# Squares and the fp16 high half of q and k on ScalarE, the fp16 copy of the probabilities on VectorE, instead of GpSimd

## The chip, the cores and the metric

The kernel runs on one core of one Trainium2 chip. The metric is the device time of one execution in microseconds (us). The engines are called PE (TensorE), DVE (VectorE), ACT (ScalarE), POOL (GpSimd) and SP (SyncE, which here only issues transfers).

## What is computed

One transformer block with adaptive layer norm, on 8 batches of 512 tokens of width 128, in fp32:

```
h = layernorm(x) * (1 + ca) + sa              # per batch
x = x + ga * attention(h)                     # 16 heads of 64
h = layernorm(x) * (1 + cb) + sb
x = x + gb * ffn(h)                           # 16 routed experts of width 64, top 4, and a shared one

attention: x = rmsnorm(h); q, k, v = x@Wq, x@Wk, x@Wv
  q = q / |q| * (q_gamma + 1) * 8             # the norm of each head's 64 values; k the same
  sim = tanh(q k^T / 50) * 50 / 8
  out = softmax(sim) v;  return out @ Wo
```

## The kernel before, in words

Everything of one core is written out by hand, engine by engine. Each engine has its own program, a function `slot(b, h)` that is called for every batch b (from -1 to 9) and head h (0 to 15); the batches 2 to 5 are a hardware loop, the others are unrolled. Within a slot each engine works strictly in the order in which its program stands, and the engines are tied together by counting semaphores alone. With s = 16b + h, one slot does, each step for another head:

- **Projection.** PE multiplies tokens by the q and k weights of a group of four heads (128 tokens x 512 columns) into the bank M6, twelve heads ahead; ACT copies that to `qk` (L508, semaphore `qk_ev`). The squares `sq` of q and k (L427, POOL, eleven ahead) are summed per head by DVE into `ss` (L990, 32 sums a group). POOL multiplies k by the gammas (L431).
- **Norms.** In the slots 0, 4, 8, 12 (and 9, 13) DVE works out 1/|q| and 1/|k| of a group with some ten tiny steps (L916 to L924, the function `inverse_root`), each waiting for the one before, and copies them to `hn` (L1115). POOL multiplies `qk` by `hn` (L457, seven ahead).
- **Split in two fp16 halves.** `qks` holds the high half (L462, POOL) and the low half (L466, POOL: `qk` minus the high half). PE turns both halves by eight transposes (L647, five ahead) into M6, and ACT copies them to `QK` (L499).
- **Attention.** PE makes the scores of head h+1 (L613, L614), ACT tanh and exp in two halves each (L480, L489) in the buffer `pr`. POOL makes the fp16 copy `ph` of the probabilities (L438, 2048 elements a partition), DVE the low half `pl` = `pr` - `ph` (L1019), and PE multiplies both by the values, `Vh` and `Vl`. `pr`, `ph` and `pl` have two buffers each. The values of q, k, v need the bank M6 one after the other: transposes, q and k, v (ACT `Vh` L530, DVE `Vl` L1001), then the next head's transposes.
- **Feed-forward.** In the slots 6 to 14 the previous batch's experts are worked on, a tile a slot, all through the bank M7: gate and up of one half of the tokens (PE), tanh (ACT L572), two products (DVE L1047, L1053, `xh` and `hb`), the same for the other half, then the weights of the routing (PE L798, DVE `hj` L1015), and the transposes of the attention's output (PE L599, ACT L555) in every other slot.
- **The rest of a batch** lies in the slots 0 to 7: output projection (L762), residuals, the second layer norm, the routing (DVE, L1211 to L1277).

For the first 27 steps of the projection (the slots of batch -1 and nearly all of batch 0) the squares are already made by ACT, from PSUM (L513); from then on by POOL. The order in DVE's slot, which matters below: products of the first half, `ss`, small steps, products of the second half, `Vl`, `hj`, `pl`, reciprocal and `O_sb` (L1030, L1032: the attention's output of the head before, divided).

Of the kernel before, what the change touches and what calls it, by code (L numbers as in the profile page):

```python
# [29 lines left out]
ALU = mybir.AluOpType  # L30
# [6 lines left out]
NT = SEQ // P  # L37
HEADS = 16
# [18 lines left out]
SQUARES_ACT = HEADS + 11  # L57
# [9 lines left out]
def block_kernel(nc, x, wqkv, wo, wg, wu, wd, wr, gq, gk, nw, ebias, cT, wmod, out):  # L67
    ctx = ExitStack()
    with ctx:
# [6 lines left out]
        def sem(name):  # L76
            return ctx.enter_context(nc.semaphore(name))
# [250 lines left out]
        sq_d = sem("sq_d")  # L328
# [58 lines left out]
        with nc.Block() as block:  # L387
# [25 lines left out]
            def _(pool):  # L413
                def slot(b, h):
                    i, s = h % GH, HEADS * b + h
                    if live(b, h, 11):

                        par, g, t = ((h + 11) // GH) % 2, (h + 11) % HEADS // GH, (h + 11) % NT
                        a = s + 11
                        hold(pool, qk_ev, a + 1)  # L420
                        if first(b, 0) and a == 0:
                            pool.wait_ge(gam_rdy, 1)
                        if act_squares(b):
                            pool.wait_ge(sqa_d, a + 1)
                        else:
                            hold(pool, ss_rdy, a)
                            nc.gpsimd.tensor_tensor(sq[:], qk[:, par, t].rearrange("p r n -> p (r n)"),  # L427
                                                    qk[:, par, t].rearrange("p r n -> p (r n)"),
                                                    ALU.mult).then_inc(sq_d, 1)
                            pool.wait_ge(sq_d, a + 1 - SQUARES_ACT)  # L430
                        nc.gpsimd.tensor_tensor(qk[:, par, t, 1], qk[:, par, t, 1], gam[:, GW * g:GW * g + GW],  # L431
                                                ALU.mult).then_inc(kg_d, 1)
                    if live(b, h):

                        hold(pool, exp_d, 2 * s + 2)
                        if not isinstance(b, int) or s >= 2:
                            hold(pool, o_ps, s - 1)
                        nc.gpsimd.tensor_scalar(ph[:, h % 2].rearrange("p a q -> p (a q)"),  # L438
                                                pr[:, h % 2].rearrange("p a q -> p (a q)"),
                                                1.0, 0.0, ALU.mult, ALU.add).then_inc(phi_d, 1)  # L440
# [10 lines left out]
                    if live(b, h, 7):  # L451

                        par, t, a = ((h + 7) // GH) % 2, (h + 7) % NT, s + 7
                        pool.wait_ge(hn_rdy, (GROUPS * b + (h + 7) // GH) + 1)
                        pool.wait_ge(kg_d, a + 1)
                        v = qk[:, par, t].rearrange("p r (h d) -> p (r h) d", d=DH)
                        nc.gpsimd.tensor_tensor(v, v, hn[:, t * 2 * GH:(t + 1) * 2 * GH].unsqueeze(2)  # L457
                                                .to_broadcast((P, 2 * GH, DH)), ALU.mult).then_inc(qn_d, 1)
                        hold(pool, qn_d, a + 1)
                        if live(b, h, 5):  # L460
                            hold(pool, t_ps, s + 5 + 1)
                        nc.gpsimd.tensor_scalar(qks[:, (h + 7) % 2, :, 0, :],  # L462
                                                qk[:, par, t].rearrange("p r (h d) -> p (r h) d", d=DH),
                                                1.0, 0.0, ALU.mult, ALU.add).then_inc(qhi_d, 1)
                        pool.wait_ge(qhi_d, a + 1)
                        nc.gpsimd.tensor_tensor(qks[:, (h + 7) % 2, :, 1, :],  # L466
                                                qk[:, par, t].rearrange("p r (h d) -> p (r h) d", d=DH),
                                                qks[:, (h + 7) % 2, :, 0, :], ALU.subtract).then_inc(qlo_rdy, 1)
# [3 lines left out]
            def _(act):  # L472
# [18 lines left out]
                def slot(b, h):  # L491
# [10 lines left out]
                    if live(b, h, 12):  # L502
# [7 lines left out]
                        if isinstance(b, int) and a < SQUARES_ACT:  # L510
                            if a:
                                act.wait_ge(ss_rdy, a)
                            nc.scalar.activation(sq[:], proj_banks(b)[0][:], ACT.Square).then_inc(sqa_d, 1)  # L513
# [9 lines left out]
                    tanh(b, h, 0)  # L523
                    if live(b, h, 8):
# [10 lines left out]
                    tanh(b, h, 1)  # L535
                    if h == 4 and batch(c):
# [48 lines left out]
            def _(pe):  # L585
# [47 lines left out]
                def slot(b, h):  # L633
# [38 lines left out]
                    if live(b, h, 12):  # L672
# [22 lines left out]
                    if live(b, h, 8):  # L695
# [188 lines left out]
            def _(dve):  # L884
# [71 lines left out]
                def slot(b, h):  # L956
# [26 lines left out]
                    if live(b, h, 11):  # L983

                        par, t = ((h + 11) // GH) % 2, (h + 11) % NT
                        if act_squares(b):
                            dve.wait_ge(sqa_d, s + 11 + 1)
                        else:
                            dve.wait_ge(sq_d, s + 11 + 1 - SQUARES_ACT)
# [328 lines left out]
```

## Time and profile before

| | |
|---|---|
| median of 3 timed runs | 1417.48 us |
| lowest and highest | 1409.81 and 1418.35 us |
| span of the profiled execution, first to last instruction | 1408.9 us |
| busy: PE, DVE, ACT, POOL | 1053.4, 1156.9, 859.5, 990.1 us |
| mean granted clock of PE, as a share of full speed | 0.910 |

The profiled execution has no time of its own beside its span; the lowest timed run is 0.9 us above that span and the median 8.6 us. Busy time is the sum of the durations of an engine's instructions. An instruction that is held up while it runs, for a port or for its data, still counts as busy, so the same instruction can have durations that differ by a factor of ten, and the shortest of them is what it needs by itself. A slot is measured from the end of one `pl` step (L1019) to the end of the next.

### The profile page before, as it was taken

Reading aid. Unit: us, or ns where it says so; the run is one execution under the profiler, and the core shown is the slowest. Engines: PE = TensorE matmul, PEld = TensorE weight load, DVE = VectorE, ACT = ScalarE, POOL = GpSimd, SP = SyncE. Lnnn points to the kernel's source line nnn. Section 1 sums busy time; section 2 is a strip of 40 time slices with the busy share of each in tenths; the row PEclk is TensorE's granted clock in tenths of the full one; section 3 lists DMA queues with packets and bytes.
Section 4 is the critical chain, followed back from the end, with each engine's and each line's share of the span. In section 5 each row is a group of like instructions: output and inputs, shape, how many; then the busy total and the mean of one; then the engine's idle time right before and its main releaser. Section 6 shows DMA issues by size and latency. Waiting matters only on the chain. (4 is left out here: it accounts for less than half of the span.)

```text
span 1408.9 us, 29317 instructions
## 1 busy us (share of the span) xinstructions
PE 1053.4 (75%) x10662; PEld 745.3 (53%) x10662; DVE 1156.9 (82%) x2125; ACT 859.5 (61%) x1172; POOL 990.1 (70%) x773
## 2 busy tenths in 40 slices
PE   3567778578786887778786778868877688777867
PEld 2444455466555664556554565546645466455544
DVE  5877789998789878998879987998879888688656
ACT  1477886556765766667656667657655576566621
POOL 2687888758986778778777688867778667775210
PEclk9989999889998999999998999989988899889988
DMA  4010001000010001000010000100010000000000
GB/s 166 5 34 16 16 17 31 16 1 17 16 39 16 17 12 30 16 16 17 17 40 16 2 16 19 39 16 17 3 30 16 16 16 17 19 13 16 16 16 7
DMA packets 19675, 30.43 MB, mean 22 GB/s; under 512 B 2112, under 2 KB 14400, under 8 KB 19392
## 3 DMA queue, kind: packets, MB, share of 16 engines
q1 hardware_dynamic: 19520, 28.40, 7.3%
q8 instruction: 92, 1.51, 0.5%
q14 instruction: 63, 0.52, 0.1%
HBM read 9.52 MB, written 2.10 MB: 8 GB/s over the span
## 5 line engine op out<-in xcount | busy, mean ns | idle before, releaser
L438 POOL TENSOR_SCALAR ph<-pr 128x2048 f16<-128x2048 f32 x128 | 248.2, 1939 | 260.1 <-ACT pr L489 259.8
L1019 DVE TENSOR_TENSOR pl<-pr,ph 128x2048 f16<-128x2048 f32 x128 | 316.7, 2474 | 4.2 <-POOL ph L438 4.2
L489 ACT ACTIVATE pr<-pr 128x1024 f32<-128x1024 f32 x256 | 270.4, 1057 | 0.0
L480 ACT ACTIVATE pr<-S 128x1024 f32<-128x1024 f32 x256 | 261.3, 1024 | 4.5 <-DVE pl L1019 4.5
L628 PE MATMUL O<-Vh,ph 128*128 128x65 f16 x2048 | 224.0, 203 | 3.3 <-DVE O_sb L1032 3.3
L629 PE MATMUL O<-Vl,ph 128*128 128x64 f16 x2048 | 223.0, 201 | 0.0
L630 PE MATMUL O<-Vh,pl 128*128 128x65 f16 x2048 | 222.7, 202 | 0.0
L466 POOL TENSOR_TENSOR qks<-qk,qks 128x512 f16<-128x512 f32 x128 | 210.2, 1642 | 10.7
L613 PE MATMUL S<-QK 128*128 128x512 f16 x512 | 206.9, 404 | 1.7 <-DMA KS<-QK 1.7
L614 PE MATMUL S<-QK,KS 128*128 128x512 f16 x512 | 204.3, 399 | 0.0
L628 PEld LDWEIGHTS O<-Vh,ph 128*128 128x128 f16 x2048 | 199.9, 103 | 7.8 <-DVE pl L1019 4.3
L629 PEld LDWEIGHTS O<-Vl,ph 128*128 128x128 f16 x2048 | 201.3, 104 | 4.8 <-issue 1.4
L499 ACT ACTIVATE QK<-M 128x1024 f16<-128x1024 f16 x128 | 130.9, 1023 | 118.1 <-PE M L647 115.7
L630 PEld LDWEIGHTS O<-Vh,pl 128*128 128x128 f16 x2048 | 200.7, 103 | 0.0
L457 POOL TENSOR_TENSOR qk<-qk,hn 128x512 f32<-128x512 f32 x128 | 140.1, 1095 | 13.8 <-DVE hn L1115 13.3
L462 POOL TENSOR_SCALAR qks<-qk 128x512 f16<-128x512 f32 x128 | 130.3, 1018 | 25.3 <-POOL qk L457 19.4
L427 POOL TENSOR_TENSOR sq<-qk 128x512 f32<-128x512 f32 x101 | 135.9, 1345 | 9.8 <-DVE ss L990 9.8
L572 ACT ACTIVATE xh<-M 128x256 f32<-128x256 f32 x126 | 48.4, 384 | 150.8 <-PE M L592 145.5
L647 PE MATMUL M<-ident,qks 128*128 128x128 f16 x1024 | 83.8, 228 | 65.8 <-DVE Vl L1001 52.4
L990 DVE TENSOR_REDUCE ss<-sq 128x8 f32<-128x512 f32 x128 | 87.0, 680 | 55.0 <-POOL sq L427 52.4
L431 POOL TENSOR_TENSOR qk<-qk,gam 128x256 f32<-128x256 f32 x128 | 110.3, 862 | 22.5 <-ACT sq L513 7.4
L647 PEld LDWEIGHTS M<-ident,qks 128*128 128x128 f16 x1024 | 67.5, 103 | 85.9 <-issue 56.4
(202 smaller groups left out, 2475.4 us busy)
## 6 DMA issues: line engine op xcount, KB each, us to landing
KS<-QK SPq DMA_DIRECT2D x64, 256.0 KB, 3.6
x_in<-in_x SPq DMA_DIRECT2D x8, 256.0 KB, 2.9
x<-in_x SPq DMA_DIRECT2D x8, 256.0 KB, 3.5
out<-hb SPq DMA_DIRECT2D x8, 256.0 KB, 2.6
pr<-in_wqkv SPq DMA_DIRECT2D x1, 1536.0 KB, 7.0
OT<-in_wg SPq DMA_DIRECT2D x1, 576.0 KB, 10.9
OT<-in_wu SPq DMA_DIRECT2D x1, 576.0 KB, 11.8
wd_sb<-in_wd SPq DMA_DIRECT2D x1, 576.0 KB, 12.8
```

What stands on the lines that cost most here:

```text
L438: nc.gpsimd.tensor_scalar(ph[:, h % 2].rearrange("p a q -> p (a q)"), pr[:, h % 2].rearrange("p a q -> p (a q)"), 1.0, 0.0, ALU.mult, ALU. ...
L457: nc.gpsimd.tensor_tensor(v, v, hn[:, t * 2 * GH:(t + 1) * 2 * GH].unsqueeze(2) .to_broadcast((P, 2 * GH, DH)), ALU.mult).then_inc(qn_d, 1)
L466: nc.gpsimd.tensor_tensor(qks[:, (h + 7) % 2, :, 1, :], qk[:, par, t].rearrange("p r (h d) -> p (r h) d", d=DH), qks[:, (h + 7) % 2, :, 0, ...
L480: nc.scalar.activation(pr[:, k, 2 * u:2 * u + 2, :], S[u][:], ACT.Tanh, scale=QSCALE * QSCALE / SOFTCLAMP).then_inc(tanh_d, 1)
L489: nc.scalar.activation(half, half, ACT.Exp, scale=SOFTCLAMP * DH ** -0.5).then_inc(exp_d, 1)
L613: mm(S[u][:, a, :], QK[:, 1, r, ks], QK[:, 0, r, :], start=True, stop=False)
L614: last = mm(S[u][:, a, :], KS[:, r, ks], QK[:, 0, r, :], start=False, stop=True)
L628: mm(o, ph[:, k % 2, t, qs], Vh[:, t, k, :], start=(t == 0), stop=False)
L629: mm(o[:, 0:DH], ph[:, k % 2, t, qs], Vl[:, t, k, :], start=False, stop=False)
L630: last = mm(o, pl[:, k % 2, t, qs], Vh[:, t, k, :], start=False, stop=(t == NT - 1))
L647: last = nc.tensor.transpose(T16[:, n, :], qks[:, (h + 5) % 2, n].rearrange("p a d -> p (a d)"), ident16[:])
L1019: V.tensor_tensor(pl[:, h % 2], pr[:, h % 2], ph[:, h % 2], ALU.subtract).then_inc(plo_rdy, 1)
```

## The change

Three kinds of POOL instructions move. The squares are all made by ACT, from the copy in `qk`, twelve heads ahead and between the first tanh and `Vh`. The high half of `qks` is made by ACT, six heads ahead, behind the second tanh; the subtraction for the low half stays on POOL and moves from seven to six heads ahead. The copy `ph` is made by DVE, right in front of `pl`. PE no longer waits for the squares in the first 27 steps.

```
@@ GpSimd
-                        hold(pool, qk_ev, a + 1)
                         if first(b, 0) and a == 0:
                             pool.wait_ge(gam_rdy, 1)
-                        if act_squares(b):
-                            pool.wait_ge(sqa_d, a + 1)
-                        else:
-                            hold(pool, ss_rdy, a)
-                            nc.gpsimd.tensor_tensor(sq[:], qk[:, par, t].rearrange("p r n -> p (r n)"),
-                                                    qk[:, par, t].rearrange("p r n -> p (r n)"),
-                                                    ALU.mult).then_inc(sq_d, 1)
-                            pool.wait_ge(sq_d, a + 1 - SQUARES_ACT)
+                        hold(pool, sqa_d, a + 1)
                         nc.gpsimd.tensor_tensor(qk[:, par, t, 1], qk[:, par, t, 1], gam[:, GW * g:GW * g + GW],
                                                 ALU.mult).then_inc(kg_d, 1)
-                    if live(b, h):
-
-                        hold(pool, exp_d, 2 * s + 2)
-                        if not isinstance(b, int) or s >= 2:
-                            hold(pool, o_ps, s - 1)
-                        nc.gpsimd.tensor_scalar(ph[:, h % 2].rearrange("p a q -> p (a q)"),
-                                                pr[:, h % 2].rearrange("p a q -> p (a q)"),
-                                                1.0, 0.0, ALU.mult, ALU.add).then_inc(phi_d, 1)
...
-                        hold(pool, qn_d, a + 1)
-                        if live(b, h, 5):
-                            hold(pool, t_ps, s + 5 + 1)
-                        nc.gpsimd.tensor_scalar(qks[:, (h + 7) % 2, :, 0, :],
+                    if live(b, h, 6):
+
+                        par, t, a = ((h + 6) // GH) % 2, (h + 6) % NT, s + 6
+                        pool.wait_ge(qhi_d, a + 1)
+                        nc.gpsimd.tensor_tensor(qks[:, (h + 6) % 2, :, 1, :],
                                                 qk[:, par, t].rearrange("p r (h d) -> p (r h) d", d=DH),
...
@@ ScalarE, behind the first tanh
+                    if live(b, h, 12):
+
+                        par, a = ((h + 12) // GH) % 2, s + 12
+                        act.wait_ge(qk_ev, a + 1)
+                        if not isinstance(b, int) or a:
+                            act.wait_ge(ss_rdy, a)
+                        nc.scalar.activation(sq[:], qk[:, par, i].rearrange("p r n -> p (r n)"),
+                                             ACT.Square).then_inc(sqa_d, 1)
@@ ScalarE, behind the second tanh
+                    if live(b, h, 6):
+
+                        par, t, a = ((h + 6) // GH) % 2, (h + 6) % NT, s + 6
+                        act.wait_ge(qn_d, a + 1)
+                        if live(b, h, 4):
+                            act.wait_ge(t_ps, a - 1)
+                        nc.scalar.activation(qks[:, (h + 6) % 2, :, 0, :],
+                                             qk[:, par, t].rearrange("p r (h d) -> p (r h) d", d=DH),
+                                             ACT.Copy).then_inc(qhi_d, 1)
@@ VectorE
                     if live(b, h):
 
+                        dve.wait_ge(exp_d, 2 * s + 2)
+                        if not isinstance(b, int) or s >= 2:
+                            dve.wait_ge(o_ps, s - 1)
+                        V.tensor_copy(ph[:, h % 2].rearrange("p a q -> p (a q)"),
+                                      pr[:, h % 2].rearrange("p a q -> p (a q)")).then_inc(phi_d, 1)
                         dve.wait_ge(phi_d, s + 1)
                         V.tensor_tensor(pl[:, h % 2], pr[:, h % 2], ph[:, h % 2], ALU.subtract).then_inc(plo_rdy, 1)
```

On ACT, a slot of the feed-forward tiles in the loop reads like this before (L572 is the tanh of the tile, L480 the attention's tanh, L489 the exp, L530 `Vh`):

```order
L572 ACTIVATE xh<-M 128x256
L477 ISA
L480 ACTIVATE pr<-S 128x1024
L530 ACTIVATE Vh<-M,rV 128x4x64
L477 REGISTER_ALU
L480 ACTIVATE pr<-S 128x1024
L489 ACTIVATE pr<-pr 128x1024
```

and the same place with the change, where the lines of the same instructions have other numbers:

```order
L557 REGISTER_ALU
L560 ACTIVATE xh<-M 128x256
L452 ISA
L455 ACTIVATE pr<-S 128x1024
L501 ACTIVATE sq<-qk 128x512
L509 ACTIVATE Vh<-M,rV 128x4x64
L452 REGISTER_ALU
L455 ACTIVATE pr<-S 128x1024
L521 ACTIVATE qks<-qk 128x8x64
L464 ACTIVATE pr<-pr 128x1024
```

The square stands in front of `Vh`, the high half behind the second tanh.

On DVE, the end of such a slot and the start of the next before:

```order
L1001 SCALAR_TENSOR_TENSOR Vl<-M,rV,Vh 128x256
L1015 TENSOR_TENSOR hj<-hb,M 128x512
L1019 TENSOR_TENSOR pl<-pr,ph 128x2048
L1030 RECIPROCAL rd<-O 128x4
L1032 TENSOR_TENSOR O_sb<-O,rd 128x4x64
L1047 SCALAR_TENSOR_TENSOR xh<-xh,M 128x256
L1053 SCALAR_TENSOR_TENSOR hb<-xh,M 128x256
L990 TENSOR_REDUCE ss<-sq 128x8
```

and with the change:

```order
L984 SCALAR_TENSOR_TENSOR Vl<-M,rV,Vh 128x256
L998 TENSOR_TENSOR hj<-hb,M 128x512
L1004 CAST ph<-pr 128x2048
L1007 TENSOR_TENSOR pl<-pr,ph 128x2048
L1018 RECIPROCAL rd<-O 128x4
L1020 TENSOR_TENSOR O_sb<-O,rd 128x4x64
L1035 SCALAR_TENSOR_TENSOR xh<-xh,M 128x256
L1041 SCALAR_TENSOR_TENSOR hb<-xh,M 128x256
L973 TENSOR_REDUCE ss<-sq 128x8
```

The copy stands between `hj` and `pl`. On POOL one slot before has six instructions:

```order
L427 TENSOR_TENSOR sq<-qk 128x512
L431 TENSOR_TENSOR qk<-qk,gam 128x256
L438 TENSOR_SCALAR ph<-pr 128x2048
L457 TENSOR_TENSOR qk<-qk,hn 128x512
L462 TENSOR_SCALAR qks<-qk 128x8x64
L466 TENSOR_TENSOR qks<-qk,qks 128x8x64
```

and with the change three are left, of which the last now waits for ACT:

```order
L417 TENSOR_TENSOR qk<-qk,gam 128x256
L435 TENSOR_TENSOR qk<-qk,hn 128x512
L441 TENSOR_TENSOR qks<-qk,qks 128x8x64
```

ACT loads one function table in each of the two programs, at its start.

## Rows read from the trace of the kernel before

**Rows 1.** The page, part 1: busy us, share of the span, instructions

```profile
PE 1053.4 (75%) x10662; PEld 745.3 (53%) x10662; DVE 1156.9 (82%) x2125; ACT 859.5 (61%) x1172; POOL 990.1 (70%) x773
```

**Rows 2.** Windows: length, busy PE, PEld, DVE, ACT, POOL, clock, DMA share, GB/s

```profile
88.23:212.40 124.17, 91.79 (x1094) 62.18 (x1095) 97.14 (x138) 98.31 (x130) 104.56 (x77) 0.92 0.08 20
704.24:747.43 43.19, 34.63 (x331) 21.71 (x329) 33.85 (x62) 26.06 (x33) 33.54 (x27) 0.91 0.12 32
747.43:785.54 38.11, 26.73 (x244) 19.45 (x243) 36.94 (x74) 19.66 (x29) 25.39 (x22) 0.75 0.06 15
785.54:806.46 20.92, 16.32 (x179) 12.18 (x180) 19.09 (x38) 14.43 (x22) 14.86 (x12) 1.00 0.01 2
806.46:831.88 25.42, 23.21 (x262) 17.51 (x261) 21.10 (x36) 19.59 (x29) 21.58 (x15) 1.00 0.09 22
831.88:845.14 13.26, 7.99 (x74) 6.25 (x73) 11.50 (x21) 6.30 (x9) 9.80 (x10) 0.75 0.00 0
845.14:871.06 25.92, 22.08 (x255) 16.46 (x254) 19.39 (x40) 19.84 (x27) 21.31 (x15) 0.96 0.09 24
1292.80:1350.10 57.30, 48.23 (x582) 33.20 (x579) 38.49 (x61) 38.06 (x51) 20.20 (x11) 1.00 0.04 11
```

**Rows 3.** A plain feature slot on DVE: start us, duration us, instruction

```profile
820.34 0.48 DVE L1001 SCALAR_TENSOR_TENSOR Vl<-M,rV,Vh 128x256 f16<-128x256 f32 x1 [0.45 <-ACT Vh L530]
...
821.34 2.69 DVE L1019 TENSOR_TENSOR pl<-pr,ph 128x2048 f16<-128x2048 f32 x1
...
824.95 0.42 DVE L1053 SCALAR_TENSOR_TENSOR hb<-xh,M 128x256 f32<-128x256 f32 x1
...
826.84 0.42 DVE L1047 SCALAR_TENSOR_TENSOR xh<-xh,M 128x256 f32<-128x256 f32 x1
...
828.17 0.48 DVE L1001 SCALAR_TENSOR_TENSOR Vl<-M,rV,Vh 128x256 f16<-128x256 f32 x1 [0.45 <-ACT Vh L530]
```

**Rows 4.** The same slot on ACT

```profile
826.43 0.38 ACT L572 ACTIVATE xh<-M 128x256 f32<-128x256 f32 x1 [0.33 <-PE M L592]
...
827.66 0.48 ACT L530 ACTIVATE Vh<-M,rV 128x256 f16<-128x256 f32 x1
```

**Rows 5.** Small norm steps on DVE, and POOL at that time

```profile
797.51 1.89 DVE L920 SCALAR_TENSOR_TENSOR nt_<-ny 128x32 f32<-128x32 f32 x1
799.43 0.98 DVE L922 TENSOR_TENSOR nt_<-nt_,nx 128x32 f32<-128x32 f32 x1
...
797.46 1.90 POOL L438 TENSOR_SCALAR ph<-pr 128x2048 f16<-128x2048 f32 x1 [1.67 <-ACT pr L489]
799.32 1.04 POOL L457 TENSOR_TENSOR qk<-qk,hn 128x512 f32<-128x512 f32 x1
```

**Rows 6.** The page, part 5: busy, mean ns, idle before

```profile
L1019 DVE TENSOR_TENSOR pl<-pr,ph 128x2048 f16<-128x2048 f32 x128 | 316.7, 2474 | 4.2 <-POOL ph L438 4.2
...
L427 POOL TENSOR_TENSOR sq<-qk 128x512 f32<-128x512 f32 x101 | 135.9, 1345 | 9.8 <-DVE ss L990 9.8
```

**Rows 7.** Single lines: shortest, median and longest in ns

```profile
L920 DVE SCALAR_TENSOR_TENSOR nt_<-ny x126: 161/196/1894, 16.7 to 1365.6; 128x32 f32<-128x32 f32 x54, 128x36 f32<-128x36 f32 x42, 128x4 f32<-128x4 f32 x30
...
L431 POOL TENSOR_TENSOR qk<-qk,gam x128: 716/729/2864, 31.2 to 1249.3; 128x256 f32<-128x256 f32 x128
...
L466 POOL TENSOR_TENSOR qks<-qk,qks x128: 1151/1166/3312, 49.2 to 1301.7; 128x512 f16<-128x512 f32 x128
...
L239 DVE CAST expand<-ph x1: 694/694/694, 7.6 to 7.6; 128x1024 f16<-128x1024 f32 x1
...
L513 ACT ACTIVATE sq<-M x15: 591/591/597, 83.5 to 200.1; 128x512 f32<-128x512 f32 x15
```

**Rows 8.** Weight splitting at the start: DVE steps in a row, and POOL

```profile
48.63 1.06 DVE L946 CAST wg_sb<-pl 128x1152 fp32r<-128x1152 f32 x1
49.61 2.30 DVE L947 TENSOR_TENSOR wg_sb<-OT,pl 128x1152 fp32r<-128x1152 f32 x1
...
49.15 1.53 POOL L466 TENSOR_TENSOR qks<-qk,qks 128x512 f16<-128x512 f32 x1
```

More of the change, by code:

```diff
@@ L56 @@
 NORM_MIN = 1e-12
-SQUARES_ACT = HEADS + 11
 RING = 2 * GH
@@ L327, in block_kernel @@
         sqa_d = sem("sqa_d")
-        sq_d = sem("sq_d")
         kg_d = sem("kg_d")
@@ L346, in live @@
             return not isinstance(b, int) or 0 <= HEADS * b + h + ahead < LAST
-        def act_squares(b):
-            return isinstance(b, int) and b < 1
         def batch(b):
@@ L458, in slot @@
                                                 .to_broadcast((P, 2 * GH, DH)), ALU.mult).then_inc(qn_d, 1)
-                        hold(pool, qn_d, a + 1)
-                        if live(b, h, 5):
-                            hold(pool, t_ps, s + 5 + 1)
-                        nc.gpsimd.tensor_scalar(qks[:, (h + 7) % 2, :, 0, :],
+                    if live(b, h, 6):
+                        par, t, a = ((h + 6) // GH) % 2, (h + 6) % NT, s + 6
+                        pool.wait_ge(qhi_d, a + 1)
+                        nc.gpsimd.tensor_tensor(qks[:, (h + 6) % 2, :, 1, :],
                                                 qk[:, par, t].rearrange("p r (h d) -> p (r h) d", d=DH),
[L464 to L468, printed above, removed]
+                                                qks[:, (h + 6) % 2, :, 0, :], ALU.subtract).then_inc(qlo_rdy, 1)
                 run(pool, slot)
@@ L509, in slot @@
                                              ACT.Copy).then_inc(qk_ev, 1)
[L510 to L513, printed above, removed]
                     if h == 3 and batch(b + 1):
@@ L679, in slot @@
                             if live(b, h, 11):
-                                pe.wait_ge(sqa_d, s + 12)
+                                pe.wait_ge(qk_ev, s + 12)
                         elif live(b, h, 5):
@@ L704, in slot @@
                             pe.wait_ge(qk_ev, s + 13)
-                            if isinstance(b, int) and s + 12 < SQUARES_ACT:
-                                pe.wait_ge(sqa_d, s + 13)
                         elif live(b, h, 5):
@@ L985, in slot @@
                         par, t = ((h + 11) // GH) % 2, (h + 11) % NT
[L986 to L989, printed above, removed]
+                        dve.wait_ge(sqa_d, s + 11 + 1)
                         V.tensor_reduce(ss[:, par, t, :], sq[:].rearrange("p (h d) -> p h d", d=DH),
```

## The prediction

> **What bounds the kernel now.** I read the busy line first: DVE is busy for 82% of the span, PE for 75%, POOL for 70% and ACT for 61% [rows 1]. No engine fills the span, so the bound changes from slot to slot. The windows cut one batch in the middle (704.24 to 871.06, 166.8 us) at the ends of `pl` steps [rows 2]. Slots 4 to 6 have DVE busy for 36.9 of 38.1 us: DVE is the bound. So nearly in slot 12 (11.5 of 13.3). In slots 9 to 11 PE is busy for 23.2 of 25.4 us and DVE for 21.1: no engine has much slack, and a ring of waits through three engines holds them together. Slots 0 to 3 have PE busy for 34.6 of 43.2, with the long output projection.
>
> How much of DVE's busy time is work is seen in the small steps. A norm step needs 0.16 to 0.20 us [rows 7]. At 797.51 one took 1.89 us and the next 0.98; POOL's copy `ph` ran from 797.46 for 1.90 us and its next product for 1.04 [rows 5]. The DVE steps end when the POOL steps end. So while POOL runs, a DVE step with both operands in SBUF stands still. It goes the other way too: POOL's subtraction needs 1.15 us and took up to 3.31 [rows 7], the difference being a `pl` step of 2.28 (`pl` alone; its mean is 2.47 [rows 6]). Steps that read PSUM (`xh`, `hb`, `Vl`) show no such spread. I took, for every DVE line in the batch, duration less the shortest of its kind: this gives about 37 of the 166.8 us: 13.5 in slots 4 to 6, 11.5 in 0 to 3, 4 each in 8 and 12, 4 in the other five.
>
> **The ring in a plain feature slot.** In [rows 3]: `Vl` to `pl` 821.34 - 820.34 = 1.00; `pl` alone 2.28; from its end (824.03) to the first `hb` 0.92; from that to the second `xh` 826.84 - 824.95 = 1.89, in which PE makes the second half and ACT its tanh; to the next `Vl` 1.33, which waits for `Vh`, and `Vh` for tanh: 827.66 - 826.43 = 1.23 on ACT [rows 4]. Sum 7.42, with the 0.41 that `pl` was held by POOL 7.83, the distance of the two `Vl`.
>
> **The change, part by part.**
>
> *`ph` off POOL, onto DVE.* 128 copies of 1.90 us leave POOL [rows 5]. The DVE cast of 1024 elements from fp32 to fp16 took 0.694 us [rows 7]. With a fixed part of 0.16 us (the shortest norm step [rows 7]) 2048 elements take 0.16 + 2 x 0.53 = 1.23, and 1.15 from start to start. Bounds: 1.07 without a fixed part, 1.39 as twice the row; I take 1.15, and it lies wholly on DVE's row of steps, in each slot.
>
> *Squares off POOL, onto ACT.* 101 with a mean of 1.35 us [rows 6] leave POOL; ACT pays 0.59 each [rows 7], 0.50 from start to start. It stands between tanh and `Vh` on the ring, so each plain slot pays 0.50. Between 0, if `Vh` had slack (the row shows DVE waiting 0.45 for it [rows 3]), and 0.60. DVE's waits for POOL's squares go, but in the plain slots `xh` is the next thing waited for at the same time, so nothing is gained there.
>
> *High half off POOL, onto ACT.* 128 leave POOL. ACT pays about the price of a square, 0.5 each behind the second tanh, off the ring: ACT is busy for 19.6 of 25.4 us in slots 9 to 11 [rows 2]. But POOL's subtraction now starts only when it is done. It ends 1.45 us after `Vh` (tanh 0.95, copy 0.5). By then DVE has done `Vl` and `hj` (1.0 us) and is in the new `ph`. So the subtraction asks for SBUF while DVE copies, and the next DVE step is `pl`. Which of the two goes first? The nearest rows are the weight splits: POOL's subtraction was asked for at 49.15 during a DVE cast (48.63, 1.06 us), took 1.53 instead of 1.15, so it ran from about 49.5 to 50.7; and the DVE subtraction that began at 49.61 took 2.30 us, where 1152 elements at the rate of `pl` need 1.35 [rows 8]. POOL got in, and DVE paid 0.95. I take 0.95 a slot; the bounds are 0 (it slips in beside a step that reads PSUM) and 1.15.
>
> The Trainium skill (SBUF — State Buffer, section on the two separate sides) says that the pair of ports shared by the two engines is locked by the one that starts first for its whole instruction. By that rule the price would be up to the whole 1.15, 0.2 more a slot, and the sum about 20 us higher; my row shows 0.95.
>
> *What POOL gives back.* It is busy for 126.5 us a batch now (the six stretches of [rows 2]), 7.9 a slot; three steps of 0.72, 1.04 and 1.15 are left [rows 5, 7], 2.9 without the time that DVE holds them. Right behind `pl` it runs the two products (1.8 us); in a feature slot DVE has PSUM steps there, in the others not. So of the 37 us I leave 5 in slots 0 to 6 and 1 elsewhere, beside the 0.95 a slot counted above.
>
> **The sum by slots.**
> - Plain ring: 7.42 + 1.15 + 0.50 + 0.95 = 10.0. In even slots PE must make the transposes ahead of the first half, and these wait for the late subtraction: 10.4. Slots 9 to 11: 25.4 becomes 10.3 + 10.4 + 10.0 = 30.7 (9 has norm steps too): +5.3. Slots 13 to 15: 25.9 becomes 10.3 + 10.4 + 8.4 = 29.1: +3.2; slot 15 has no tile, and there the chain transposes, `QK`, projection, square, `Vh`, `Vl`, `ph`, subtraction sets 8.4.
> - Slot 12: the ring and 0.9 of norm steps = 10.9, from 13.3: -2.4.
> - Slots 7 and 8: 10.7 and 10.9, from 20.9: +0.7.
> - Slots 4 to 6: DVE busy 36.9 - 13.5 + 3 x 2.1 + 4.3 left of the contention = 34.0, and 1.2 idle as now: 35.2, from 38.1: -2.9.
> - Slots 0 to 3: contention gives 7 of its 11.5, the new steps take 8.4, but here PE's projection and DVE's waits (9.3 us idle) set part of it. I take 40.3, from 43.2: -2.9.
>
> Together +1.0 us a batch, 6 us for batches 1 to 6. The first batch (124.2 us, squares on ACT already, no tiles) has plain slots of about 7.4 that become 8.0, and three norm slots that gain about 1 each: +6. In the last, slots 0 to 7 give -3.9 by the rows above; slots 8 to 15 (57.3 us, 7.2 each, little POOL work [rows 2]) get the copy on a ring with some slack: +0.65 each, +5. So +1. The start before 88 us stays: ACT no longer holds PE there, but DVE's weight splits set most of it. Sum: +13 to +14 us on the profiled execution (span 1408.9); the same on the median gives **1431 us**, +1.0%. That is also about what a measurement of this kernel can tell from no change.
>
> **The rivals.**
> - *Faster: the subtraction costs DVE nothing.* If POOL's remaining step falls beside PSUM reads, or `pl` goes first and the transposes have slack for it, 0.95 goes in the 13 slots of a batch that DVE bounds: 12 us a batch, -90 in all, about 1345; with half of it 1385. For it: norm steps lost more to POOL's `ph` than to anything else, and my 5 us left over may be 2. Against it: [rows 8]. It decides from some 0.85 us a slot downwards: there the sum is at zero.
> - *Slower: `pl` goes first and the transposes come too late.* Then the subtraction starts at the end of `pl`, 4.4 us after `Vh`, the transposes 1.2 later, and to the next tanh of the tile there are still transposes 0.5, scores and down 1.5, projection 1.05, first product 1.0, then 2.25 to `Vl`: 11.9 us a plain slot, 10.2 without a tile. That is 14 us a batch on top: about 1540.
> - *No change.* Of the forecast's own spread half lies within 1%. The Trainium skill (Perfetto Trace Analysis, Optimizing Scalar/DVE Operations) warns that moving operations between the two engines that share a port might not help; as a mechanism here: POOL's 1.90 us of `ph` held DVE for 1.89 once [rows 5], and DVE's 1.23 us replaces it. Where every `ph` held DVE so, the move would gain 0.7 a slot; where it ran beside PSUM steps, it costs 1.15. The two balance, as in my sum: about 1417.
> - *The change doesn't do what it says.* If Square or the strided copy needed another function table, ACT would reload it twice a slot; the program has one load, as before, so I give it nothing.
>
> **How the numbers follow.** Forecast's mechanism 0.59, of it 0.27 within 1% and 0.32 above; late transposes 0.12; the free subtraction 0.28; a small rest, slower, 0.01. Chances: faster 0.28, same 0.27, slower 0.45. A systematic 0.4 us a slot is 51 us, so the forecast's own range is 1380 to 1482. Eight in ten: from 1355 (part of the faster rival left out) to 1500 (most of the late transposes left out).
>
> **What the profile after would show.** DVE cast `ph` at 1.2 us; `pl` mean near 3.2 with POOL's subtraction ending inside it; plain slots of 10 us with POOL idle over half the time; norm steps at 0.2 mostly and slots 4 to 6 and 12 shorter; ACT busy near 990, POOL near 500. I am wrong if `pl` stays at 2.3, if PE waits long for the low half before its transposes, or if the granted clock moves: slots 4 to 6 and 12 have 0.75 now [rows 2], and evener slots could raise it.

## The result and the profile after

The changed kernel takes 1425.13 us (median of 5 runs, 1423.96 to 1429.27), the kernel before 1417.48 us (5 runs, 1409.81 to 1418.53): a ratio of 1.0084, 95% interval 1.0057 to 1.0110. The ratio is the one on record; the two medians alone divide to 1.0054. It is slower, since the whole interval lies above 1, and near the 1% that I had called the bound of no change. The profiled executions stand further apart, 1408.9 and 1423.4 us of span, since that of before was at the low end of its runs.

The busy line of the page after, against [rows 1]:

```profile
PE 1071.7 (75%) x10662; PEld 737.2 (52%) x10662; DVE 1184.0 (83%) x2253; ACT 975.4 (69%) x1401; POOL 682.9 (48%) x416
```

POOL has lost a third of its busy time, and DVE is about where it was: what the cast and the longer `pl` add there, shorter norm and routing steps nearly give back. The costliest groups of the page after (form, count | busy us, mean ns | idle time before them and what ended most of it), against [rows 6]:

```profile
L441 POOL TENSOR_TENSOR qks<-qk,qks 128x512 f16<-128x512 f32 x128 | 195.0, 1524 | 536.1 <-ACT qks L521 536.1
L1007 DVE TENSOR_TENSOR pl<-pr,ph 128x2048 f16<-128x2048 f32 x128 | 389.8, 3045 | 4.4
L417 POOL TENSOR_TENSOR qk<-qk,gam 128x256 f32<-128x256 f32 x128 | 313.3, 2447 | 12.7 <-DVE gam L961 7.1
...
L635 PE MATMUL M<-ident,qks 128*128 128x128 f16 x1024 | 88.1, 235 | 194.1 <-POOL qks L441 187.6
...
L1004 DVE CAST ph<-pr 128x2048 f16<-128x2048 f32 x128 | 160.2, 1252 | 0.0
L984 DVE SCALAR_TENSOR_TENSOR Vl<-M,rV,Vh 128x256 f16<-128x256 f32 x120 | 57.9, 482 | 89.8 <-ACT Vh L509 89.4
...
L501 ACT ACTIVATE sq<-qk 128x512 f32<-128x512 f32 x128 | 80.7, 631 | 38.0 <-DVE ss L973 37.8
```

`ph` costs DVE 1.25 us, and `pl` has gone from 2.47 to 3.05. POOL sits idle for 536 us in front of its subtraction (the low half), because ScalarE's high half is not there yet, and PE waits 188 us for that subtraction.

A plain feature slot after (slot 10), in start us, duration us, instruction, on DVE and then on POOL and PE. It answers to [rows 3, 4].

```profile
828.98 0.42 DVE L1041 SCALAR_TENSOR_TENSOR hb<-xh,M 128x256 f32<-128x256 f32 x1
829.31 0.68 DVE L973 TENSOR_REDUCE ss<-sq 128x8 f32<-128x512 f32 x1
830.93 0.42 DVE L1035 SCALAR_TENSOR_TENSOR xh<-xh,M 128x256 f32<-128x256 f32 x1 [0.94 <-ACT xh L560]
831.39 0.42 DVE L1041 SCALAR_TENSOR_TENSOR hb<-xh,M 128x256 f32<-128x256 f32 x1
832.73 0.48 DVE L984 SCALAR_TENSOR_TENSOR Vl<-M,rV,Vh 128x256 f16<-128x256 f32 x1 [0.93 <-ACT Vh L509]
833.13 0.68 DVE L998 TENSOR_TENSOR hj<-hb,M 128x512 f32<-128x512 f32 x1
833.73 1.22 DVE L1004 CAST ph<-pr 128x2048 f16<-128x2048 f32 x1
834.98 3.12 DVE L1007 TENSOR_TENSOR pl<-pr,ph 128x2048 f16<-128x2048 f32 x1
```

```profile
834.20 1.75 POOL L441 TENSOR_TENSOR qks<-qk,qks 128x512 f16<-128x512 f32 x1 [4.56 <-ACT qks L521]
835.92 2.78 POOL L417 TENSOR_TENSOR qk<-qk,gam 128x256 f32<-128x256 f32 x1
```

```profile
836.01 0.62 PE L635 MATMUL M<-ident,qks 128*128 128x128 f16 x8 [1.17 <-POOL qks L441]
```

POOL's subtraction is issued at 834.20, during the cast, and takes 1.75 us where it needs 1.15: it stands until the cast ends near 834.95, then runs to 835.95. `pl`, next on DVE, takes 3.12 where it needs 2.29. Behind it POOL's gamma product takes 2.78 where it needs 0.72: it now stands until `pl` ends. PE waits 1.17 us for the subtraction, but its transposes are over at 836.63 and `pl` ends at 838.10, and DVE goes without a pause from `Vl` through `pl` to the next `hb`: this slot waits for `pl` and not for the transposes. From `Vl` (822.68, in the slot before) to `Vl` (832.73) are 10.05 us.

The windows of the same batch as in [rows 2], cut at the same `pl` steps (the first line is the first batch, the last the end of the last one; columns as there):

```profile
97.61:225.10 127.49, 93.11 (x1094) 62.20 (x1093) 100.97 (x153) 106.47 (x147) 75.45 (x47) 0.90 0.08 20
720.94:760.88 39.94, 33.25 (x329) 21.12 (x327) 34.10 (x66) 29.61 (x41) 22.98 (x14) 0.93 0.13 35
760.88:795.23 34.35, 24.83 (x246) 17.27 (x244) 32.86 (x77) 24.37 (x36) 17.36 (x12) 0.85 0.07 17
795.23:818.06 22.83, 18.83 (x181) 13.29 (x181) 19.41 (x39) 16.01 (x25) 10.40 (x6) 0.93 0.01 2
818.06:848.08 30.02, 24.01 (x262) 17.56 (x261) 24.81 (x39) 22.36 (x35) 16.55 (x10) 1.00 0.07 19
848.08:858.22 10.14, 8.37 (x89) 6.09 (x87) 9.53 (x21) 8.53 (x13) 5.57 (x4) 1.00 0.00 1
858.22:888.10 29.88, 22.39 (x241) 16.07 (x240) 24.06 (x43) 21.15 (x32) 15.95 (x10) 0.92 0.08 21
1300.33:1364.75 64.42, 49.16 (x570) 33.36 (x568) 49.17 (x68) 37.37 (x50) 4.52 (x3) 0.97 0.04 10
```

Slots 0 to 6 and 12 are shorter than before, slots 9 to 11 and 13 to 15 longer, as are slots 7 and 8, and the batch is 167.2 us against 166.8. The mean of batches 2 to 6 is 165.8 in both kernels. Cut at the ends of `pl`, the 14.5 us of the span lie here: the first `pl` ends at 97.6 instead of 88.2 (**+9.4**); the first batch 127.5 instead of 124.1 (+3.3); from there to the end of batch 6 +0.6; the last batch +1.4; what comes behind the last `pl` -0.1. (Rounded one by one, these add up to 14.6.)

### The profile page after: what moved, and what is told of

Read it like the earlier page. It is cut to its first block and busy times, and to the rows that moved or that the text cites. A ratio compares the mean times of both kernels' runs of the same rounds, so it can differ in the third digit from the quotient of the medians.

```text
span 1423.4 us, 29059 instructions
## 1 busy us (share of the span) xinstructions
PE 1071.7 (75%) x10662; PEld 737.2 (52%) x10662; DVE 1184.0 (83%) x2253; ACT 975.4 (69%) x1401; POOL 682.9 (48%) x416
## 5 line engine op out<-in xcount | busy, mean ns | idle before, releaser
L1007 DVE TENSOR_TENSOR pl<-pr,ph 128x2048 f16<-128x2048 f32 x128 | 389.8, 3045 | 4.4
L417 POOL TENSOR_TENSOR qk<-qk,gam 128x256 f32<-128x256 f32 x128 | 313.3, 2447 | 12.7 <-DVE gam L961 7.1
L616 PE MATMUL O<-Vh,ph 128*128 128x65 f16 x2048 | 205.9, 197 | 3.2 <-DVE O_sb L1020 3.2
L617 PE MATMUL O<-Vl,ph 128*128 128x64 f16 x2048 | 205.4, 195 | 0.0
L618 PE MATMUL O<-Vh,pl 128*128 128x65 f16 x2048 | 205.3, 196 | 0.0
L435 POOL TENSOR_TENSOR qk<-qk,hn 128x512 f32<-128x512 f32 x128 | 157.1, 1227 | 48.8 <-DVE hn L1103 48.8
L1004 DVE CAST ph<-pr 128x2048 f16<-128x2048 f32 x128 | 160.2, 1252 | 0.0
L984 DVE SCALAR_TENSOR_TENSOR Vl<-M,rV,Vh 128x256 f16<-128x256 f32 x120 | 57.9, 482 | 89.8 <-ACT Vh L509 89.4
L483 ACT ACTIVATE qk<-M 128x512 f32<-128x512 f32 x116 | 69.3, 597 | 85.6 <-PE M L580 82.8
L501 ACT ACTIVATE sq<-qk 128x512 f32<-128x512 f32 x128 | 80.7, 631 | 38.0 <-DVE ss L973 37.8
```

The lines of the kernel that those rows point to most:

```text
L616: mm(o, ph[:, k % 2, t, qs], Vh[:, t, k, :], start=(t == 0), stop=False)
L617: mm(o[:, 0:DH], ph[:, k % 2, t, qs], Vl[:, t, k, :], start=False, stop=False)
L618: last = mm(o, pl[:, k % 2, t, qs], Vh[:, t, k, :], start=False, stop=(t == NT - 1))
L1004: V.tensor_copy(ph[:, h % 2].rearrange("p a q -> p (a q)"), pr[:, h % 2].rearrange("p a q -> p (a q)")).then_inc(phi_d, 1)
L1007: V.tensor_tensor(pl[:, h % 2], pr[:, h % 2], ph[:, h % 2], ALU.subtract).then_inc(plo_rdy, 1)
```

## The experiments

All start from the changed kernel. "First `pl`" is its end; "first batch" is from there to the `pl` of slot 15 of batch 0; a steady batch is the mean of batches 2 to 6; "plain" is the period of slot 11, its mean over them. Ratios are to the kernel before on the same chip (medians 1410.8 to 1413.8 us for e1 to e12), as on record; the quotient of two medians differs from them by up to 0.3%.

| kernel | us | ratio, 95% | first `pl` | first batch | steady | plain |
|---|---|---|---|---|---|---|
| before | 1417.48 | 1 | 88.2 | 124.1 | 165.8 | 8.0 |
| after | 1425.13 | 1.0084 (1.0057 to 1.0110) | 97.6 | 127.5 | 165.8 | 10.0 |
| e1 high half first | 1373.53 | 0.9724 (0.9697 to 0.9752) | 90.5 | 116.3 | 160.8 | 9.5 |
| e2 square behind `Vh` | 1457.69 | 1.0331 (1.0310 to 1.0352) | 97.7 | 164.4 | 163.9 | 9.5 |
| e3 `ph` on GpSimd | 1537.4 | 1.0882 (1.0848 to 1.0916) | 97.1 | 147.5 | 181.5 | 11.0 |
| e4 high half on GpSimd | 1365.27 | 0.9673 (0.9651 to 0.9694) | 88.7 | 115.8 | 159.6 | 9.9 |
| e5 squares on GpSimd | 1429.78 | 1.0114 (1.0090 to 1.0137) | 98.8 | 126.3 | 166.7 | 9.5 |
| e6 high half first, start only | 1417.66 | 1.0031 (1.0014 to 1.0048) | 90.6 | 126.8 | 165.8 | 10.0 |
| e7 a quarter of the low half | 1334.1 | 0.9446 (0.9423 to 0.9468) | 93.8 | 111.3 | 154.9 | 9.3 |
| e8 e4 and e2 together | 1360.82 | 0.9630 (0.9591 to 0.9669) | 85.8 | 111.0 | 159.8 | 9.9 |
| e9 high half behind `qk` | 1363.17 | 0.9654 (0.9611 to 0.9696) | 90.8 | 115.8 | 159.4 | 9.5 |
| e10 e9 and e2 together | 1359.36 | 0.9620 (0.9577 to 0.9664) | 89.5 | 112.5 | 159.4 | 9.7 |
| e11 e9, low half first on GpSimd | 1387.64 | 0.9812 (0.9788 to 0.9836) | 90.3 | 115.1 | 163.8 | 9.2 |
| e12 e11 and e2 together | 1373.56 | 0.9712 (0.9687 to 0.9736) | 89.2 | 113.6 | 162.0 | 8.7 |

**What the subtraction in front of `pl` costs: e7, e4, e1.** e7 leaves three quarters of the low half out (that part stays at zero) and moves nothing.

```
-  tensor_tensor(qks[:, (h + 6) % 2, :, 1, :], <all 8 head rows>, ...)
+  tensor_tensor(qks[:, (h + 6) % 2, 0:GH // 2, 1, :], <2 head rows>, ...)
```

> GpSimd forms the low half of q and k for 2 of the 8 heads' rows of a tile only (the rest stays zero: three quarters of the subtraction are left out), so that its instruction is some 0.4 us instead of 1.15; nothing is moved. If pl is late by what GpSimd's subtraction holds, pl falls from 3.13 to 2.3 to 2.5 us, a plain slot from 10.0 to 9.2, a steady batch from 165.8 to 155 to 159 us, and the time from 1425 to 1350 to 1385. Rival: pl's length is not on the ring, or another GpSimd instruction (the gamma product) takes the place in front of pl: pl stays over 3.0 us, and the time within 1415 to 1430.

Measured: 1334.1 us, below the 1350 to 1385 that I expected. The same place of a plain slot, DVE and POOL:

```profile
765.73 1.22 DVE L1005 CAST ph<-pr 128x2048 f16<-128x2048 f32 x1
766.99 2.40 DVE L1008 TENSOR_TENSOR pl<-pr,ph 128x2048 f16<-128x2048 f32 x1
```

```profile
766.21 1.03 POOL L442 TENSOR_TENSOR qks<-qk,qks 128x128 f16<-128x128 f32 x1 [2.27 <-ACT qks L522]
767.20 2.77 POOL L418 TENSOR_TENSOR qk<-qk,gam 128x256 f32<-128x256 f32 x1
```

The small subtraction again gets in behind the cast (766.95) and ends at 767.24; `pl` loses 0.11 instead of 0.84. The plain slot loses 0.73 of its 10.0, exactly that difference, and the steady batch 10.9, a little below 16 times 0.73. The granted clock is 1.00 in slots 9 to 11 of both kernels, so it has no part in this. So the subtraction between `ph` and `pl` is on the ring. The whole kernel is 5.5% faster than before, but not by this one cost alone: of the 91.6 us that the span loses against the changed kernel, 3.8 lie in the start and 16.2 in the first batch, which is 1.1 a slot and more than `pl` gives back. I didn't take that part apart. With that said, it is the "faster" rival, with its condition met by force.

What `pl` pays comes out the same way in the traces of the changed kernel, e1, e4, e7 and e9: it is the part of POOL's instruction that is left when `pl` starts, less 0.14 to 0.15 us. In the changed kernel the subtraction has 0.97 left (834.98 to 835.95) and `pl` loses 0.83; in e7 it is 0.25 and 0.11. In 12 slots of e9 the norm product has 0.86 to 0.87 left, and `pl` loses 0.72. So the price is set by when POOL asks and how long its instruction is, and not by which one it is.

e4 puts the high half back on GpSimd, ahead of the low half there (squares and `ph` stay where the change has them). e1 leaves it on ScalarE but moves it to the front of the slot:

```
e1, ScalarE's slot:
+  high half(h + 6)
   QK copy; exp; qk copy; tanh 0; square; Vh; tanh 1
-  high half(h + 6)
```

```
e4:
-  ScalarE, behind tanh 1:              high half(h + 6)
+  GpSimd, behind norm product(h + 7):  high half(h + 7); low half(h + 7)
```

> The changed kernel, with high and low half back on GpSimd, seven heads ahead; square on ScalarE and ph on VectorE stay. Theory (lateness of the low half): the start returns from 97.6 to below 90 us, transposes don't wait, and GpSimd's 0.62 us step more holds VectorE now and then: 1370 to 1400 us. Rival (it is the number of GpSimd steps that hold VectorE, not their place): 1425 or more, with pl still near 3 us.

> The changed kernel, with ScalarE's high half moved from behind the second tanh to the front of its slot, where it idles for the transposes; nothing else changes. Theory (the late low half is what eats the relief): the high half no longer ends during the copy ph, so GpSimd's subtraction doesn't get in between ph and pl; pl falls from a mean of 3.05 us to near 2.4, the transposes' 188 us of waiting for the low half goes, the plain slot falls from 10.0 to about 9.1, and the start before the first pl returns from 97.6 to about 88 us: 1330 to 1365 us in all. Rival 1 (the copy ph on VectorE is what costs; the low half's place is worth nothing): above 1410 us. Rival 2 (GpSimd's other two steps take the subtraction's place in front of pl): pl stays near 3 us and the time falls only by the start, to about 1415.

Both are faster than before, by 3.3% and 2.8%: e4 a little more than I expected, e1 less (1373.5 for at most 1365). The median `pl` is 2.29 us in both against 3.13, but in their plain slot 11 the cast is now held (1.57 for 1.22) and the slot is 9.9 and 9.5, where e1's expectation had 9.1. Both also give most of the start back.

**The start: e6.** The high half at the front in the 16 slots ahead of the first batch alone: e1's edit with `if first(b, 0)`, and the old place otherwise.

> The high half stands at the front of ScalarE's slot only in the 16 slots ahead of the first batch; all else is the changed kernel. If the 9.4 us that the start lost come from the high half standing behind the square and V's high half, the first pl ends at 90 instead of 97.6 us and the time is 1416 to 1419, the steady batches unchanged at 165.8. Rival: the start is set by DVE's weight splits and the wait for ss alone: the first pl stays at 97 us and the time at 1425.

The first `pl` ends at 90.6, steady batches stay at 165.8, and the ratio falls from 1.0084 to 1.0031 (interval to 1.0048): 7 of the 9.4 us are the place of the high half, as expected. The other 2.4 stay open. ScalarE and the low half in the changed kernel, then ScalarE in e6:

```profile
57.19 0.63 ACT L501 ACTIVATE sq<-qk 128x512 f32<-128x512 f32 x1
57.72 0.46 ACT L509 ACTIVATE Vh<-ACC,rV 128x256 f16<-128x256 f32 x1
58.08 0.62 ACT L521 ACTIVATE qks<-qk 128x512 f16<-128x512 f32 x1
60.64 1.02 ACT L474 ACTIVATE QK<-M 128x1024 f16<-128x1024 f16 x1 [1.95 <-PE M L635]
```

```profile
58.77 1.15 POOL L441 TENSOR_TENSOR qks<-qk,qks 128x512 f16<-128x512 f32 x1 [1.41 <-ACT qks L521]
```

```profile
60.40 0.63 ACT L510 ACTIVATE sq<-qk 128x512 f32<-128x512 f32 x1
60.93 0.46 ACT L518 ACTIVATE Vh<-ACC,rV 128x256 f16<-128x256 f32 x1
61.29 0.62 ACT L476 ACTIVATE qks<-qk 128x512 f16<-128x512 f32 x1
62.13 1.02 ACT L483 ACTIVATE QK<-M 128x1024 f16<-128x1024 f16 x1 [0.22 <-PE M L644]
```

With nothing of the attention yet to cover them, the high half, the low half and the transposes run one after the other: ScalarE waits 1.95 us for the transposes. In e6 the high half is made one slot's length ahead of its transposes, and ScalarE waits 0.22.

**The square on the ring: e5, e2.** e5 takes the squares back to GpSimd for batches 1 and later; e2 puts ScalarE's square behind `Vh`.

```
e5, batches 1 and later:
-  ScalarE: square(h + 12), behind tanh 0
+  GpSimd:  square(h + 11), ahead of gamma product(h + 11)
e2, ScalarE's slot:
-  tanh 0; square; Vh; tanh 1; high half
+  tanh 0; Vh; square; tanh 1; high half
```

> Only the squares go back to GpSimd for batches 1 and later (the high half stays on ScalarE, the cast of the probabilities on DVE). If the ring ph, pl, scores, tanh, square, V's high half, V's low half sets a plain slot, it loses the square's 0.5 us: 10.0 becomes 9.5, a steady batch goes from 165.8 to near 161 us and the time from 1425 to near 1392. Rival: GpSimd's queue decides (the square of 1.15 us stands ahead of the low half, and pl holds whatever is queued there), the low half lands behind pl and the transposes wait for it, as with the cast on GpSimd (1537): then 1440 or more.

> The changed kernel, with the square behind Vh instead of in front of it; the high half stays where it is. Theory (the square lies on the ring tanh, Vh, Vl in plain slots): 0.5 us less a slot in some 12 of 16 slots, so 35 to 50 us less than the changed kernel, about 1380; VectorE's wait for Vh falls from 0.93 to about 0.4 us. Rival (Vh has slack elsewhere, or the gamma product, now later, gets in front of pl): within 10 us of 1425.

In both the plain slot falls to 9.5: DVE's wait for `Vh` is 0.45 instead of 0.93, so the square was 0.5 of the ring, as priced. But neither is faster, and neither time fits what I expected or the rival that I named (1430 for 1392 or over 1440; 1458 for 1380 or 1415 to 1435). In e5 the squares hold DVE elsewhere (a steady batch of 166.7, with slot 2 at 8.9 but slots 0, 7, 8 and 12 at 11 to 13), and GpSimd's squares, standing behind `pl`, have a mean of 2.40 us. In e2 the steady batch is 1.9 shorter, and the first batch 37 us longer. Slot 3 of the first batch, in the changed kernel:

```profile
120.56 1.16 POOL L441 TENSOR_TENSOR qks<-qk,qks 128x512 f16<-128x512 f32 x1 [2.09 <-ACT qks L521]
```

```profile
120.73 3.13 DVE L1007 TENSOR_TENSOR pl<-pr,ph 128x2048 f16<-128x2048 f32 x1
```

The same slot in e2, DVE, POOL and ACT:

```profile
129.36 2.29 DVE L1007 TENSOR_TENSOR pl<-pr,ph 128x2048 f16<-128x2048 f32 x1
```

```profile
129.70 2.97 POOL L441 TENSOR_TENSOR qks<-qk,qks 128x512 f16<-128x512 f32 x1 [2.35 <-ACT qks L521]
```

```profile
129.00 0.63 ACT L521 ACTIVATE qks<-qk 128x512 f16<-128x512 f32 x1
...
133.38 1.02 ACT L474 ACTIVATE QK<-M 128x1024 f16<-128x1024 f16 x1 [2.33 <-PE M L635]
```

Here `pl` started 0.34 before the subtraction was issued. `pl` is not held (2.29), and the subtraction stands until it ends (2.97 instead of 1.15); the transposes wait for it, then the copy of `QK`, and the slot that follows is 10.8 us. The first batch has 11.0 us a slot, and 8.5 in the changed kernel, where POOL asks 0.2 to 0.3 us before `pl` in all 16 slots. This is the rival "`pl` goes first and the transposes come too late", reached by a shift of half a microsecond.

**`ph` back on GpSimd: e3.**

```
-  DVE:    ph, ahead of pl
+  GpSimd: ph, behind gamma product(h + 11), ahead of norm product(h + 7)
```

> The changed kernel, with the fp16 copy ph back on GpSimd, in its old place in GpSimd's order; squares and high half stay on ScalarE. If ph on VectorE costs 1.15 us a slot on the ring and gives back 1.9 us of port time: plain slots 8.9 to 9.3 instead of 10.0, but norm and routing slots (4 to 6, 8, 12) 1 to 1.5 us longer, so within 20 us of 1425. If the relief of the port came from ph alone, 1450 or more. If ph was pure cost, 1350 or less. In all of these the start stays at 97 us.

1537.4 us, the slowest, and the "1450 or more" of the expectation. DVE, POOL and PE around one `pl`:

```profile
942.78 2.28 DVE L1010 TENSOR_TENSOR pl<-pr,ph 128x2048 f16<-128x2048 f32 x1
```

```profile
943.25 2.82 POOL L449 TENSOR_TENSOR qks<-qk,qks 128x512 f16<-128x512 f32 x1 [1.64 <-ACT qks L529]
...
951.11 1.90 POOL L424 TENSOR_SCALAR ph<-pr 128x2048 f16<-128x2048 f32 x1 [4.36 <-ACT pr L472]
```

```profile
946.13 1.03 PE L643 MATMUL M<-ident,qks 128*128 128x128 f16 x8 [2.56 <-POOL qks L449]
```

It is the same rival in the steady batches: without a cast on DVE the subtraction comes just after `pl` has begun, and PE waits 2.56 us. In the change as made, it is the 1.2 us cast that lets POOL ask in time.

That is not all that e3 loses. For every DVE step other than `ph` and `pl` I took its duration over the shortest of its kind, summed over a steady batch: 35.0 us before, 7.2 in the changed kernel, 27.5 in e3. So 20 of the 28 us that the change frees in the norm and routing steps come from `ph` leaving POOL, and e3 gives them up again, while `pl` wins back only 12. How e3's 15.7 us a batch divide between this and the late transposes is not shown.

**Can the subtraction be brought clear of both? e9 to e12, e8.** e9 puts the high half right behind the copy of `qk`; e11 also turns GpSimd's slot from gamma product, norm product, low half to low half, norm product, gamma product. e8, e10 and e12 are e4, e9 and e11 with e2's edit.

```
e9, ScalarE's slot:
+  QK copy; exp; qk copy; high half; tanh 0; square; Vh; tanh 1
e11, GpSimd's slot besides:
-  gamma(h + 11); norm(h + 7); low half(h + 6)
+  low half(h + 6); norm(h + 7); gamma(h + 11)
```

> The high half stands on ScalarE right behind the copy of q and k out of PSUM, where ScalarE idles 0.86 us a plain slot for the feature projections, so that GpSimd's low half runs some 3 us ahead of ph and pl instead of between them. If what GpSimd does between ph and pl is the cost, pl is 2.3 us in most slots, a plain slot 9.2 to 9.4 (10.0 in the changed kernel, 9.27 with three quarters of the low half left out), a steady batch 155 to 158 us, the first pl ends near 91 us, and the time is 1330 to 1350. Rival: another instruction of GpSimd's queue (gamma or norm product) takes the place between ph and pl, as in the version with the high half at the front (10.0 in two of four plain slots): 1365 to 1380.

> The high half behind the copy of q and k as in the 1363 us version, and GpSimd's slot in the order low half, norm product, gamma product, none of which then waits for this slot's square: all three should be over some 1 us before ph starts. If GpSimd's instructions around ph and pl are all that a plain slot loses, ph is 1.2 and pl 2.3 us, a plain slot 9.1 to 9.2, a steady batch 153 to 156 us and the time 1315 to 1335. Rival: what is taken off ph and pl comes back elsewhere (DVE's other instructions, or a transpose or a norm that comes too late): 1355 or more.

> As the version with GpSimd's order turned, and ScalarE's square behind V's high half, which nobody on GpSimd waits for any more in the same slot. The wait of V's low half falls from 0.92 to 0.45 us: a plain slot 8.7, a steady batch 148 to 152 us, the time 1275 to 1305. Rival: GpSimd's three products slip back to ph (with the square alone moved, ph and pl were late by 0.9 to 1.2 us a slot): 1340 or more.

In e9 the subtraction ends 3 us ahead of `ph` and `pl` is 2.29; but the norm product is now what runs as `ph` comes:

```profile
826.73 1.05 POOL L435 TENSOR_TENSOR qk<-qk,hn 128x512 f32<-128x512 f32 x1
```

```profile
827.26 1.60 DVE L1004 CAST ph<-pr 128x2048 f16<-128x2048 f32 x1
828.89 2.29 DVE L1007 TENSOR_TENSOR pl<-pr,ph 128x2048 f16<-128x2048 f32 x1
```

The cast loses 0.38 here and 0.88 in slot 13: the rival named there, though the time, 1363, lies just under its range. In e11 `ph` is 1.22, `pl` 2.29 and the plain slot 9.2, and in e12 8.7, both as expected from the ring to 0.1 us. Yet both lose to e9 as a whole, which was the rival. Slot 12 of e11, POOL and DVE:

```profile
819.97 1.16 POOL L414 TENSOR_TENSOR qks<-qk,qks 128x512 f16<-128x512 f32 x1 [7.21 <-ACT qks L491]
821.09 1.04 POOL L423 TENSOR_TENSOR qk<-qk,hn 128x512 f32<-128x512 f32 x1
```

```profile
820.02 1.16 DVE L906 SCALAR_TENSOR_TENSOR nt_<-ny 128x32 f32<-128x32 f32 x1
821.21 0.97 DVE L908 TENSOR_TENSOR nt_<-nt_,nx 128x32 f32<-128x32 f32 x1
```

GpSimd's three products in one piece now meet the norm steps, which take 1.16 and 0.97 instead of 0.19. Slots 8 and 12 go to 11.1 and 11.3 us (9.9 to 10.3 in e9 and e10), and DVE stands 2.09 us for a tanh in the slot behind slot 12. Why PE is late there I didn't take apart.

> As the version with the high half behind the copy of q and k, and the square behind V's high half. If the wait of V's low half for its high half (0.92 us a plain slot) is what remains of the ring, it falls to 0.45: a plain slot 8.8 to 8.9, a steady batch near 152 us, 1305 to 1320 in all. Rival: the gamma product, which needs the square, comes 0.5 us later and with the norm product behind it lands between ph and pl: plain slots stay at 9.3 or more and the time at 1335 to 1370.

> High half on GpSimd as in the 1365 us version, and ScalarE's square behind V's high half instead of ahead of it. The ring loses another 0.45 us a plain slot (9.5 becomes 9.1): a steady batch 159.6 becomes 155 us and the time 1325 to 1345. Rival: as in the version with the square alone moved behind, which lost its first batch (175 instead of 127 us): the gamma product and with it the low half land behind pl, and the time is 1365 or more.

e10 (1359) and e8 (1361) are within each other's intervals and the fastest that compute everything, 3.8 and 3.7% below before; e9 (1363) lies within these intervals too. e2's edit gave nothing in their steady batches (159.4 and 159.8, as without it): DVE's wait for `Vh` fell from 0.92 to 0.45 us, but GpSimd's products now hold `ph` and `pl` by 1.0 us together in slot 11, and by less before. It helped in the first batch, 3 to 5 us. Both expectations, of 152 and 155 us a batch, were wrong, their rivals right in kind. (The "175 instead of 127 us" in e8's expectation mixes two stretches; over the same 15 slots it is 164.4 and 127.5.)

## Why the prediction came out as it did

- **The total was right partly by luck.** On the profiled execution the sum was +13 to +14 us, 0 in the start, +6 in the first batch, +6 in batches 1 to 6 and +1 in the last; measured +14.5, as +9.4, +3.3, +0.6 and +1.4. The start that I had put at nothing made up for the 8 us too much elsewhere. The mechanism in the slots, next, was right.
- **The plain ring.** Predicted 10.0; measured 10.0 in slots 9 to 11. Term by term: `ph` 1.22, and 1.25 from start to start, for 1.15 (0.1 too low); the square 0.5, by e2 and e5; the subtraction 0.84 for 0.95, by the two lengths of `pl`, and 0.73 of it shown on the ring by e7. The misses of `ph` and of the subtraction cancel. That POOL gets in between two DVE steps, read from [rows 8], is what made the difference between slower and faster, as e1, e4, e7 and e9 show.
- **The lock rule of the Trainium skill** (SBUF — State Buffer, the section on the two separate sides) says that the engine that starts first has the shared ports for its whole instruction. The traces agree in both directions: POOL's gamma product stands for the rest of `pl`, and `pl` pays what is left of POOL's subtraction less 0.14 us. My 1.15 by that rule was too high, because only 0.97 us of the subtraction lay behind the start of `pl`: `pl` paid 0.84 for the full one and 0.11 for the quarter.
- **The slots of a batch.** Predicted 40.3, 35.2, 21.6, 30.7, 10.9 and 29.1 us for slots 0 to 3, 4 to 6, 7 and 8, 9 to 11, 12 and 13 to 15; the windows give 39.9, 34.4, 22.8, 30.0, 10.1 and 29.9. No term is off by more than 1.2, and they cancel: 167.8 predicted, 167.2 measured in this batch. One of them was not worked out: for slots 0 to 3 the figures that I gave (7 us gained, 8.4 added) lead from 43.2 to 44.6, and I took 40.3. That it fits 39.9 is a good guess and no more. Over batches 1 to 6 the forecast was +6 and the measured part +0.6; 5 us over six batches is finer than these rows carry.
- **The relief of DVE's small steps** was right: of 37 us held in this batch I left 6; by the same count, without `ph` and `pl`, 7.2 are left in a steady batch of 35.0. (Of the 37, the part called "the other five" slots belongs to seven.)
- **The start was the step that failed.** I wrote that it stays, because DVE's weight splits set most of it. It grew by 9.4 us, two thirds of the 14.5 that the span lost. I had costed the chain high half, low half, transposes for slots in which `pl` and the scores cover it, and not for the slots ahead of the first batch, where nothing does. e6 shows it for 7 of the 9.4.
- **The first batch** +3.3 for +6, **the last** +1.4 for +1.
- **The rivals.** The faster one did not happen, but e7, e4 and e1 show that its condition was the right one: with most of `pl`'s hold gone the same change is 2.8 to 5.5% faster, part of it in the start and the first batch. The late transposes did not happen either; e2's first batch shows them, at 11.0 us a slot (I had 11.9, or 10.2 without a tile, and the first batch has none), and so does e3's plain slot, at 11.0. That e3's 1537 us lies near my 1540 is chance: e3 has another `ph` and held norm steps besides. The table reload did not happen; the no-change case was right in the steady batches only.
- **The signs of being wrong.** I had written that I am wrong if PE waits long for the low half before its transposes. It did wait, 188 us in all, and the sign was a poor one: in the plain slot DVE's `pl` ended 1.5 us behind those transposes, so the wait cost nothing there. In the start it did cost.
- **Busy times.** ACT 975 for 990. POOL 683 for 500: I left too little for the time that POOL's products stand while DVE holds them. The gamma product (L417 above) alone has 2.45 us of mean for 0.72, some 220 us in all.
- **The clock.** Granted 0.910 before and 0.916 after over the span; in slots 4 to 6 and 12 it rose from 0.75 to 0.85 and 1.00, as I had said it might. Those windows are still DVE's, so I give it no share of the gain.

Counted as above, the change as a whole takes 28 us a batch of hold off DVE's other steps, and pays for it with the longer DVE row and with `pl`, which is held in every slot: 12.7 us a steady batch for 3.2. The place of one 0.6 us copy on ScalarE decided whether that was a gain.

## What to carry to other kernels

When a step goes to another engine, look at what its result lets loose and what the neighbour is doing at that moment: here the consumer on GpSimd asked in the middle of a DVE step, and the step behind paid. Cost a chain that is hidden in the steady state once more for the slots in which the pipeline fills. After a local gain has been shown in one kind of slot, sum over all kinds: e12 had the shortest plain slot of all (8.7 us) and was still slower than e8, e9 and e10.

## What the runs showed that I had not expected

- The order of two requests half a microsecond apart decides between two states. If GpSimd asks during the cast it goes next and `pl` pays 0.84; if it asks 0.2 to 0.5 us after `pl` has begun (e2's first batch, the row of e3), it stands for 1.7 to 1.9 us and its consumers pay instead. The second cost more here: 11.0 us a slot against 8.5 in the first batch.
- A GpSimd product that runs already when a DVE cast comes delays the cast (1.60 for 1.22), and none of the orders tried for GpSimd's 2.9 us a slot was free: it showed up in `pl`, in `ph` or in the norm steps.
- Most of what left the norm and routing steps came from one instruction, `ph`: with squares and high half gone from POOL but `ph` still there (e3), 27.5 of the 35.0 us of hold remain.
